# Routing of the last batch in pieces between expert tiles, and an end in halves

**Trace summary.** How to read it: one execution, slowest core, us unless ns; L and a number is a source line. 1 busy time by engine, 2 the same in 40 slices (tenths; PEclk the granted TensorE clock), 3 DMA queues, 4 the chain that set the end, 5 groups by cost and what they waited for, 6 DMA issues and landing times.

```text
span 304.2 us, 7077 instructions
## 1 busy us (share of the span) xinstructions
PE 249.9 (82%) x2286; PEld 145.1 (48%) x2286; DVE 219.5 (72%) x576; ACT 160.5 (53%) x275; POOL 168.5 (55%) x301
## 2 busy tenths in 40 slices
PE   4968698889999799987988899846999999999200
PEld 4524333323534344433444367634777787787200
DVE  6559999998889689897899837539455555555860
ACT  3553566767696576955878754311233333333161
POOL 7635745565374657758678454642365565344630
PEclk9968979999999799999999999997899999999855
DMA  6476033323022312233210241004313431125051
GB/s 178 102 197 162 14 87 94 81 81 90 0 76 75 90 41 72 74 92 92 82 31 11 69 94 45 28 17 119 103 53 96 104 94 44 38 71 160 5 172 34
DMA packets 32835, 24.09 MB, mean 79 GB/s; under 512 B 5652, under 2 KB 31735, under 8 KB 32776
## 3 DMA queue, kind: packets, MB, share of 16 engines
q1 hardware_dynamic: 28016, 18.15, 22.3%
q0 software_dynamic: 2624, 4.47, 4.7%
q10 hardware_dynamic: 2160, 1.02, 1.3%
HBM read 10.56 MB, written 6.80 MB: 57 GB/s over the span
## 4 chain that ended last, share of the span: by engine, by line
PE 50%; DVE 26%; ACT 7%; POOL 6%; issue 5%; ACTq 2%; DMA 1%; POOLq 0%; SPq 0%; DVEq 0%
PE slot L1614 13%; DVE negm L994 11%; PE pvo L1630 7%; PE pvo L1368 6%; PE slot L1622 4%; PE slot L1350 4%; PE slot L1330 3%; PE slot L1323 2%; ACT Pt L859 2%; DVE stats L1010 2%; POOL rows_scratch L613 2%; PE misc L1606 2%; PE misc L1376 1%; ACTq L359 1%; PE misc L1388 1%
## 5 line engine op out<-in xcount | busy, mean ns | idle before, releaser
L994 DVE TENSOR_REDUCE negm<-slot 128x2 f32<-128x1024 f32 (+2 forms) x96 | 96.1, 1041 | 16.0 <-PE slot L1330 15.7
L859 ACT ACTIVATE Pt<-slot 128x1024 f32<-128x1024 f32 (+1 forms) x96 | 80.8, 880 | 29.7 <-PE slot L1350 29.7
L716 POOL DMA_INDIRECT chosen_scratch<-Ks,Qs x39 | 38.6, 991 | 35.9 <-ACT Ks L908 29.9
L1614 PE MATMUL slot<-GUW,Pt 128*128 x156 | 55.4, 479 | 0.0
L587 POOL TENSOR_SCALAR_AFFINE_SELECT Pt<-Pt 128x512 f32<-128x512 f32 x56 | 35.5, 643 | 35.5 <-ACT Pt L859 35.4
L1368 PE MATMUL pvo<-Pt,V 128*9 128x128 f32 (+3 forms) x512 | 47.5, 444 | 1.8 <-POOL Pt L587 1.8
L1191 DVE COPY Pt<-slot 128x256 f32<-128x256 f32 x39 | 16.5, 424 | 39.5 <-PE slot L1622 39.5
L613 POOL DMA_INDIRECT rows_scratch<-rows,place x32 | 31.6, 986 | 23.6 <-ACT Ks L908 10.9
L908 ACT ACTIVATE Ks<-pvo,Qs 128x128 f32<-128x128 f32 x39 | 14.3, 367 | 51.1 <-PE pvo L1630 51.1
L1350 PE MATMUL slot<-Qs,Ks 64*128 64x512 bf16 (+3 forms) x256 | 32.3, 310 | 6.6 <-DVE negm L994 6.5
L1330 PE MATMUL slot<-Ks,Qs 64*128 64x512 bf16 (+3 forms) x256 | 33.8, 306 | 0.0
(11 more groups left out here) (224 smaller groups left out, 364.2 us busy)
## 6 DMA issues: line engine op xcount, KB each, us to landing
Qs<-rows_scratch SPq DMA_DIRECT2D x39, 65.0 KB, 1.9
Qs<-early SPq DMA_DIRECT2D x12, 128.0 KB, 2.5
Qs<-DW SPq DMA_DIRECT2D x12, 128.0 KB, 2.4
Ks<-DW SPq DMA_DIRECT2D x12, 128.0 KB, 2.4
GUW<-in_L_ffn_gate_proj_dram SPq DMA_DIRECT2D x8, 176.0 KB, 2.4
GUW<-in_L_ffn_up_proj_dram SPq DMA_DIRECT2D x8, 176.0 KB, 2.5
Ks<-early SPq DMA_DIRECT2D x9, 128.0 KB, 2.8
rows_scratch<-fill SPq DMA_DIRECT2D x8, 130.0 KB, 1.9
```

The lines of the kernel that those rows point to most:

```text
L716: pool.indirect_dma_start(chosen_scratch, bass.IndirectOffsetOnAxis(xg[:, j, C:C + 1].bitcast(U32), 0), ys[:, j, :], None, bounds_check=2 ...
L859: act.activation(p_view(g % 2, kb)[:, h0:h0 + heads, :].rearrange("p (c a) q -> p a c q", a=2), t_view(u, k_slot(g, u)), ACT.Exp, scale=SC ...
L994: dve.tensor_reduce(negm[:, g % 2, :, h0 // 2:(h0 + heads) // 2, qb], s_view(u, q_slot(g, u)), AX_X, ALU.max, negate=True).then_inc(max_do ...
L1614: pe.matmul(slot[two][:, w * T:w * T + F], xgT[:, two, :], GUW[:, bass.ds(e, 1), w, :].rearrange("p e f -> p (e f)"), start=True, stop=Tru ...
```

**Starting point.**

| what | value |
|---|---|
| median of three runs | 307.04 us |
| profiled execution's own time | 305.91 us |
| its span | 304.2 us |
| TensorE busy, share of the span | 249.9 us, 82% |
| VectorE busy | 219.5 us, 72% |
| ScalarE busy | 160.5 us, 53% |
| GpSimd busy | 168.5 us, 55% |
| granted TensorE clock, 195 to 205 us | 1.00 |
| granted TensorE clock, 205 to 212 us | 0.76 |
| granted TensorE clock, 212 to 221 us | 0.81 |
| granted TensorE clock, 228 to 283 us | 1.00 |
| chain that ended last, shares by engine | TensorE 50%, VectorE 26%, ScalarE 7%, GpSimd 6% |

**Task.**

```python
# x: (4, 512, 128), 16 heads of 8 channels, 8 experts, 352 hidden channels
x = layernorm(x + attention(x))                       # causal, lora_linear in and out
scores = einsum('btd,de->bte', x, router_w)
probs = softmax(scores, axis=-1)
weights, idx = top_k(probs, 2)
weights = weights / sum(weights, axis=-1, keepdims=True)
# each expert: down(silu(gate(x)) * up(x)) over the tokens that chose it
ffn = sum over the two chosen experts of weight * expert(x)
x = layernorm(x + ffn)
```

**Patch.** The choice of the last batch's experts is cut in two: scores are copied ahead of Silu, `choose_two` stands ahead of the copy of hidden rows in step 6, and `mark_chosen` behind the product. The shares of the two experts are computed by GpSimd for the last batch (power, addition, power of -1, product), ahead of the last two of the first six result scatters, and no longer by VectorE. The last tables are cut into six pieces, one in each of steps 9 to 14, and places stand behind the product of step 7. The third batch's eight rows of scatters are each given a wait of their own, the last four one for each of the first tiles. A one-column Silu stands ahead of ScalarE's last copy of attention results. The last batch's adds, statistics and deviations run in two halves, the first half ahead of the older batch's shift.

```diff
 # GpSimd
             scatter_rows(B - 2, 0)
+            pool.wait_ge(exp_done, NU * (G - 1) + 3)
             scatter_rows(B - 2, 1)
-            pool.wait_ge(exp_done, NU * (G - 1) + 3)
+            pool.wait_ge(exp_done, NU * (G - 1) + 5)
             scatter_rows(B - 2, 2)
+            pool.wait_ge(exp_done, NU * G)
             scatter_rows(B - 2, 3)
-            pool.wait_ge(exp_done, NU * G)
-            scatter_rows(B - 2, 4)
-            scatter_rows(B - 2, 5)
-            pool.wait_ge(gate_full, 1)
-            scatter_rows(B - 2, 6)
-            scatter_rows(B - 2, 7)
+            for tile in range(4):
+                pool.wait_ge(gate_full, tile + 1)
+                scatter_rows(B - 2, 4 + tile)
...
-            def power_gap():
+            def last_gates():
+                b = B - 1
+                first, second = (rows[:, b % 2, j, :, C + 1] for j in range(2))
                 pool.wait_ge(gap_ready, B)
-                pool.tensor_tensor(egap[:, :], euler[:, :], gap[:, :], ALU.pow).then_inc(egap_ready, 1)
+                pool.tensor_tensor(egap[:, :], euler[:, :], gap[:, :], ALU.pow).then_inc(gate_chain, 1)
+                pool.wait_ge(gate_chain, 1)
+                pool.tensor_scalar(gap[:, :], egap[:, :], 1.0, None, ALU.add).then_inc(gate_chain, 1)
+                pool.wait_ge(gate_chain, 2)
+                pool.tensor_tensor(first, gap[:, :], minus_one[:, :], ALU.pow).then_inc(gate_chain, 1)
+                pool.wait_ge(gate_chain, 3)
+                pool.tensor_tensor(second, first, egap[:, :], ALU.mult).then_inc(gates_done, 1)
...
-            for j in range(1, FIRST_RESULTS):
+            for j in range(1, FIRST_RESULTS - 2):
                 scatter_results(j)
-            power_gap()
+            last_gates()
+            for j in range(FIRST_RESULTS - 2, FIRST_RESULTS):
+                scatter_results(j)
+            pool.wait_ge(gates_done, 1)
...
-            for b in range(B):
-                last_deviation(b)
+            for b in range(B - 1):
+                last_deviation(b, b, 0, TB)
+            last_deviation(B - 1, B - 1, 0, TB // 2)
+            last_deviation(B, B - 1, TB // 2, TB)
 # ScalarE
+            act.activation(shift2[:, 0, 0:1], bqk[:, 0:1], ACT.Silu)
             copy_pv(G - 1)
...
             def expert_step(s):
+                if s == 6:
+                    copy_scores(B - 1)
                 if s < ET:
                     silu(s)
...
-                if s == 6:
-                    copy_scores(B - 1)
 # VectorE: choose = choose_two (top, topi, gap) + mark_chosen (topf, hot, hots, hot_sum);
 # gates (addition, reciprocal, product) leaves place_rows and is called for batches 0 to 2 only;
 # tables = list_lengths, list_ends, lists_passed, tiles_lists, tiles_firsts, tiles_rows, lists_stopped
...
+                if s == 6:
+                    choose_two(B - 1)
+                if s == 8:
+                    fills()
+                if s == 9:
+                    list_lengths(PHASES - 1)
+                if s == 10:
+                    list_ends(PHASES - 1)
+                if s == 11:
+                    lists_passed(PHASES - 1)
+                if s == 12:
+                    tiles_lists(PHASES - 1)
+                if s == 13:
+                    tiles_firsts(PHASES - 1)
+                if s == 14:
+                    tiles_rows(PHASES - 1)
                 if 1 <= s <= ET:
                     copy_hT(s - 1)
-
-                if s == 6:
-                    choose(B - 1)
-                if s == 7:
-                    place_rows(B - 1)
-                    fills()
                 if s < ET:
                     hidden(s)
...
-                if s == 8:
-                    tables(2)
+                if s == 6:
+                    mark_chosen(B - 1)
+                if s == 7:
+                    place_rows(B - 1)
...
+            add_last(back_loaded[B - 1], 0, TB // 2)
             shift(B - 2)
-            add_last()
-            shift(B - 1)
+            add_last(late_back, TB // 2, TB)
+            shift(B - 1, TB // 2)
+            dve.wait_ge(rstd_ready, 2 * B + 1)
```

More of the change, by code:

```diff
@@ L182, in causal_attention_then_top2_experts @@
         minus_half = sb("minus_half", [P, TB])
+        minus_one = sb("minus_one", [P, TB])
         x1T = reuse(T)
@@ L317, in causal_attention_then_top2_experts @@
         rows_done, late_back = sem("rows_done"), sem("late_back")
+        gate_chain, gates_done = sem("gate_chain"), sem("gates_done")
         S_UNITS = [(3, 0, 2), (3, 2, 2), (2, 0, 2), (2, 2, 2), (1, 0, 4), (0, 0, 4)]
@@ L528, in _ @@
             pool.memset(minus_half[:, :], -0.5)
+            pool.memset(minus_one[:, :], -1.0)
             pool.memset(euler[:, :], math.e)
@@ L748, in _, with last_deviation @@
                 scatter_results(j)
[L750 to L754, removed]
-            for b in range(B):
-                last_deviation(b)
+            def last_deviation(n, b, t0, t1):
+                pool.wait_ge(stats_ready, B + n + 1)
+                pool.tensor_scalar(veps2[:, b, t0:t1], mv2[:, b, t0:t1, 1], EPS, None, ALU.add).then_inc(veps_ready, 1)
+                pool.wait_ge(veps_ready, B + n + 1)
+                pool.tensor_tensor(rstd2[:, b, t0:t1], veps2[:, b, t0:t1], minus_half[:, t0:t1], ALU.pow).then_inc(rstd_ready, 1)
+            for b in range(B - 1):
+                last_deviation(b, b, 0, TB)
+            last_deviation(B - 1, B - 1, 0, TB // 2)
+            last_deviation(B, B - 1, TB // 2, TB)
         @block.scalar
@@ L1006, in normalize, with statistics @@
                                   ALU.mult).then_inc(y_done, 1)
-            def statistics(src, mean_variance):
-                for t in range(TB):
+            def statistics(src, mean_variance, t0=0, t1=TB):
+                for t in range(t0, t1):
                     last = dve.bn_stats(stats[:, t, :], src[:, t, :])
                 link(last)
-                for t in range(TB):
+                for t in range(t0, t1):
                     last = dve.bn_aggr(mean_variance[:, t, :], stats[:, t, :])
@@ L1030, in shift_mean, with choose_two @@
                                          op0=ALU.mult, op1=ALU.mult).then_inc(shift1_ready, 1)
-            def choose(b):
+            def choose_two(b):
                 dve.wait_ge(scores_copied, b + 1)
@@ L1041, in choose, with mark_chosen @@
                 link(last)
+            def mark_chosen(b):
                 link(dve.tensor_copy(topf[:, :, :].rearrange("p j t -> p t j"), topi[:, :, 0:2]))
@@ L1049, in choose, with gates @@
                     dve.tensor_reduce(hot_sum[:, :], hots[:, :, :].rearrange("p t e -> p e t"), AX_X, ALU.add).then_inc(hot_ready, 1)
-            def place_rows(b):
+            def choose(b):
+                choose_two(b)
+                mark_chosen(b)
+            def gates(b):
                 dve.wait_ge(egap_ready, b + 1)
@@ L1057, in place_rows @@
                 dve.tensor_tensor(rows[:, b % 2, 1, :, C + 1], gap[:, :], egap[:, :], ALU.mult)
+            def place_rows(b):
                 dve.wait_ge(prefix_full, b + 1)
@@ L1076, in whole_tiles, with list_of, list_lengths, list_ends @@
                 return dve.tensor_reduce(out, over[:, :, :], AX_X, ALU.add)
-            def list_tables(p, lists):
-                first, n = TILES_FROM[p], TILES_FROM[p + 1] - TILES_FROM[p]
+            def list_of(p):
+                lists = E if p < PHASES - 1 else LISTS
+                n = TILES_FROM[p + 1] - TILES_FROM[p]
                 past_p = past[:, 0:n * lists].rearrange("p (t l) -> p t l", l=lists)
                 pastn_p = pastn[:, 0:n * lists].rearrange("p (t l) -> p t l", l=lists)
-                expert_p, first_p, behind_p = expert_f[:, 0:n], first_f[:, 0:n], behind[:, 0:n]
-                def over_tiles(row):
-                    return row.rearrange("p (a l) -> p a l", a=1).broadcast_to([P, n, lists])
+                return lists, n, past_p, pastn_p, expert_f[:, 0:n], first_f[:, 0:n], behind[:, 0:n]
+            def list_lengths(p):
+                lists = list_of(p)[0]
+                dve.wait_ge(counted, p + 1)
+                link(whole_tiles(finish[:, lists - E:lists], p, P - 1 if p < PHASES - 1 else 0))
                 dve.tensor_tensor(to_next[:, 0:lists], finish[:, 0:lists], starts[:, 1:lists + 1], ALU.subtract)
                 link(dve.tensor_tensor(left[:, 0:lists], finish[:, 0:lists], starts[:, 0:lists], ALU.subtract))
+            def list_ends(p):
+                lists = list_of(p)[0]
                 link(dve.tensor_tensor(products[:, 0:lists, 0:lists], lower[:, 0:lists, 0:lists],
@@ L1096, in list_tables, with lists_passed, over_tiles, tiles_lists @@
                 link(dve.tensor_reduce(ends[:, 0:lists], products[:, 0:lists, 0:lists], AX_X, ALU.add))
+            def lists_passed(p):
+                lists, n, past_p, pastn_p, _, _, _ = list_of(p)
+                def over_tiles(row):
```

(34 more changed lines are left out.)

**Outcome.** The kernel now needs 3.1% less time.

The changed kernel takes 295.18 us (median of 10 runs, 293.11 to 297.79) against 305.54 us of the kernel before (median of 10, 301.67 to 307.47): a ratio of 0.969, interval 0.964 to 0.975. The profiled execution has a span of 294.4 us, against 304.2 us.

A forecast was written before the change was run, and what follows sets the result against it. The prediction took VectorE, held by a wait for GpSimd's power and then by the tables, to bound the expert tiles: 307.0 - 11.4 + 0.3 - 1.6 = 294.3 us, 291 to 298.5 in 8 of 10.

The forecast's parts named there:

- its mechanism: Expert tiles while the last batch is routed: VectorE, not TensorE, sets the pace; nine tiles take 33.25 us against 20.6 undisturbed.
- A piece: Last tables in six pieces of 0.8 to 1.1 us, put where VectorE idles 1.05 us: TensorE loses nothing or a tenth.
- The lower clock: TensorE's granted clock fell to 0.76 of full between 205 and 212 us; no separate time was given for it.
- The next bound: After the change, the scatter of the last batch's rows holds tile 17; it moves along and costs some 0.3 us more.
- the term for the tiles: Nine tiles from 194.98 us: 20.6 + 1.2 us for prefix matmuls and waits = 21.8 us, about 11.4 us less.
- The end: First half's adds waited for the older batch's shift until 292.67, VectorE free at 291.05; reordering and halves gain 1.6 us.
- a base of 307.0: Time of the kernel before, in us, from which the predicted gains were subtracted.
- The side parts: Early Silu table and the third batch's single scatters: they touch no wait of TensorE.

**Why the prediction was right, and where its terms were off.**

The forecast of 294.3 us met 295.18 us, and its mechanism is the measured one: the kernel before lost its time because VectorE, in program order, could not serve the expert tiles while the last batch was routed. TensorE waited 4.17 and 2.62 us for it, and its clock fell. Tile 17 is the first tile whose rows wait for the last batch; once the wait for GpSimd's power is gone and the tables stand in pieces, it starts 9.5 us sooner after tile 7 (33.05 to 23.53 us), and the whole is 10.4 us faster.

- **Both parts of the change are needed, at about 4 to 5 us each.** With the tables alone put back in one block the kernel took 299.97 us, and TensorE waited 4.24 us for VectorE; with the shares alone put back on VectorE, behind GpSimd's late power, it took 298.18 us and waited 2.74 us. Tile 17 came 4.83 and 4.08 us later. Their sum, 8.91 us, comes near the 9.52 us of the whole, and the wait ahead of the small matmuls that count places fell by the missing 0.6 us (0.8 us before, 0.2 us after, since the choice is started ahead of the copy of hidden rows). This is no exact account: in both runs part of the wait for tile 17's rows vanished too.
- **A piece costs TensorE nothing.** The prediction read that VectorE idles 1.05 us of every tile and that the pieces take 0.8 to 1.1 us. It held: through steps 9 to 14 the tiles keep their 2.29 us.
- **The lower clock was part of the old cost.** The prediction noted the granted clock of 0.76 but priced the stretch only as a whole. With the tables or the shares put back, the wait of 4.24 or 2.74 us was followed by 6.5 us at a mean of 0.74 of the full 2.4 GHz, an estimated 1.7 us, so a wait for VectorE cost its own length and that again in part. In the kernel before, the lower clock cost some 3.4 us by the same estimate. Taking the work out of TensorE's way gave back both. A wait of 1.6 us in the changed kernel was followed by a full clock.
- **The next bound was named wrongly.** The prediction said that the scatter of the last batch's rows would hold tile 17 next, for 0.3 us. What held it, for 1.57 us, was SyncE: eight fills of the lists' free places and four loads of tiles stand in one queue at about 1.1 us each, start when the counts are known (near 200 us) and end with the last fill landing at 215.6 us, while the scatter had been issued by 212.8. That queue was hidden before, when the scatter ended at 225 us. With the four loads issued ahead of the fills, tile 17 came 1.74 us earlier, and from tile 7's gate matmul to tile 16's 21.99 us passed, close to the 21.8 us that the prediction had added up for these nine tiles. So the term for the tiles was right in size, and the loss behind it was mis-sized by about 1.4 us.
- **The end was mis-sized most.** The prediction took 1.6 us, because VectorE was free at 291.05 us and the adds started at 292.67. It looked at the engine that held the queue and not at the load: in the kernel before, the first half of the last batch's results landed at 291.85 us, so that only 0.8 us of the 1.6 were to be had; in the changed kernel VectorE waits for that load until 282.90, 7.05 us after the last scatter's start. Of these 7 us the last scatter takes 2.37 us to land and the load 4.02 us; no order of work on VectorE shortens that. The Trainium skill (DMA: Bandwidth & Descriptors, Anatomy of one DMA) gives a DMA issued from GpSimd a fixed cost of about 2.0 us, most of it the wait for the receipt of the write. The scatter's 2.37 us lies near that; no run here shows what it is made of. The load took 3.0 to 4.0 us in the six profiled executions, and why is open: with the old end put back alone it landed 1.0 us before the adds, which then waited for the older batch's shift, a step of its normalization, and began just as late; with the shares alone put back on VectorE it took 3.18 us, the adds began 0.8 us sooner after the last scatter, and so did the end of the span.
- **What ended the kernel was not the store.** The halves bring the issue of the last store forward by 0.57 us, but the end of the span only by 0.1 us, and the median did not change (295.06 us with the old end, 295.18 us with the halves). In all six profiled executions the span ends behind GpSimd's DRAIN, the last instruction of its program, which ends 6.8 us after GpSimd's last power; in the changed kernel that is at 294.15 us, 4.3 us after the last store landed. So the end is worth what GpSimd's last power gains, here 0.1 us of the 1.6 predicted.
- **The total was closer than its terms, by chance.** The prediction's gain was 12.7 us from a base of 307.0; measured were 10.4 us from a base that with ten runs is 305.54. The lower base hid 1.5 of the 2.3 us.
- **The side parts show nothing in the tiles.** From the gate of tile 0 to that of tile 7 it took 18.29 us before and 18.31 us after, with the early Silu table and the third batch's scatters changed, as the prediction said; no run took them alone. One detail of the prediction was wrong: the product that VectorE held until 203.99 us was that of step 7, not 8.

**What to carry to other kernels.**

Where a pipeline of tiles leaves an engine idle a fixed time in every tile, side work cut to that size and placed in the gap was free here, and a block of the same work was paid in full, with the clock behind it. A wait in an engine's queue for work of another engine that itself waits for the pipeline closes a loop through the tiles; look for it before shortening the work. When a bound moves by ten microseconds, follow every other queue that must be done by that time (here SyncE's loads and fills). Read from the trace when the data of a held operation landed before crediting its reordering, and which instruction ends the span before crediting an earlier store.

**What was not expected of the hardware.**

TensorE's granted clock was still 1.00 in the wait itself and fell behind it: a mean of 0.74 in the 6.5 us after waits of 4.24 and 2.74 us, though TensorE was busy in all of them. Dense SyncE issues from a register's address took about 1.1 us each (eight fills in 8.19 us), so that twelve small transfers make a queue of 13 us. GpSimd's closing DRAIN ended 6.8 us after its last power in every profiled execution, and with it the span; whether less work of GpSimd at the end would shorten that, no run here shows.
